# Shared expert units between logits and experts, expert loads behind the last attention, transposes half by DMA

## The diff under test

The attention's transposes go half by DMA from round 0 on. The eight expert loads that were issued ahead of the attention's rounds are issued behind them, five ahead of the store of the normed rows and three behind it; the last two stand behind the store of the expert weights of the tokens. Shared unit 0 runs ahead of the rank products and unit 1 ahead of the first count. The counts and comparisons of the second set of 16 experts move from the experts' units into the shared ones, the comparisons of the third set ahead of the first expert unit. ScalarE's first two silu go ahead of the exponential of the weights.

```diff
-        PLACES_AT = (1, 3, 5)
+        PLACES_AT = (1, 3)
-        DMA_FROM = 24
+        DMA_FROM = 0
...
-            for i in range(EARLY):
-                sp.dma_start(slots[i], experts[i]).then_inc(S(f"slot{i // 2}"), 16)
-
-            for n in range(DMA_FROM, NT * EH):
+            def load(first, end):
+                for i in range(first, end):
+                    sp.dma_start(slots[i], experts[i]).then_inc(S(f"slot{i // 2}"), 16)
+
+            for n in range(NT * EH):
                 sp.wait_ge(S("E_u"), n + 1)
-                sp.wait_ge(S("E_oP"), n - NU + 1)
+                if n >= NU:
+                    sp.wait_ge(S("E_oP"), n - NU + 1)
                 sp.dma_start_transpose(e_uT[:, n % NU, ON_PE:NT, :],
                                        e_u[:, n % NU, ON_PE * P:]).then_inc(S(f"E_uD{n % NU}"), 16)
 
+            sp.wait_ge(S("E_wp"), 2)
+            load(0, 5)
             sp.wait_ge(S("ln_row"), NT * LNS)
             h_rows = h_dram.rearrange("(t p) d -> p t d", p=P)
             sp.dma_start(h_rows[:, :, 0:D], hrow[:]).then_inc(S("h_out"), 16)
-            for i in range(EARLY, SLOTS):
-                sp.dma_start(slots[i], experts[i]).then_inc(S(f"slot{i // 2}"), 16)
+            load(5, EARLY)
             sp.wait_ge(S("F_wG"), 1)
             sp.dma_start(h_rows[:, :, D:D + NE], f_wG).then_inc(S("h_out"), 16)
+            load(EARLY, SLOTS)
...
+            def shared(n):
+
+                turn_hidden(n)
+                if n + 2 < NT:
+                    pe.wait_ge(S("F_hh"), n + 1)
+                    shared_up(n + 2, n + 2)
+                if n >= 1:
+                    shared_down(n - 1, n - 1)
+
+            pe.wait_ge(S("shd_in"), 16)
             for t in range(2):
                 shared_up(t, t)
+            pe.wait_ge(S("F_df"), 1)
+            shared(0)
             pe.wait_ge(S("F_mask"), 1)
...
-            pe.wait_ge(S("F_df"), 1)
+            shared(1)
             places(0, range(1))
-            for n, (kind, g) in enumerate(units):
+            for n in range(2, NT):
+                if n == NT - 1:
+                    x_turn(0, n)
+                    up(NT)
+                    pe.wait_ge(S("F_xgT"), 1)
+                shared(n)
+                if n == 3:
+                    places(0, range(1, 4))
+                if n == 5:
+                    places(1)
+            for g in range(NG):
+                n = NT + g
                 for g1 in gathered_at(n):
                     x_turn(g1, n)
-                if 0 < n < len(units) - 1:
+                if g + 1 < NG:
                     up(n + 1)
...
+                if g in PLACES_AT:
+                    pe.wait_ge(S("F_y"), g)
+                    places(PLACES_AT.index(g) + 2)
...
             compare(0, range(NT), range(4))
-            hidden(0)
+            hidden(2)
             tokens(0, range(1))
-            hidden(1)
             compare(0, half[0], range(4, QE))
-            hidden(2)
+            hidden(3)
             compare(0, half[1], range(4, QE))
-            hidden(3)
+            hidden(4)
             tokens(0, range(1, 4))
-            for n in range(4, NT):
-                hidden(n)
+            compare(1, half[0])
+            hidden(5)
+            compare(1, half[1])
+            hidden(6)
+            tokens(1)
+            hidden(7)
+            compare(2, half[0])
+            compare(2, half[1])
             dve.wait_ge(S("F_num"), 2)
...
             place_weights(0)
-            compare(1, half[0])
...
                 if g in PLACES_AT:
-                    tokens(PLACES_AT.index(g) + 1)
+                    tokens(PLACES_AT.index(g) + 2)
                 if g + 1 < NG:
                     place_weights(g + 1)
-                if g < 5:
-                    compare((g + 3) // 2, half[(g + 1) % 2])
+                if g in (1, 2):
+                    compare(3, half[g - 1])
```

More of the change, by code:

```diff
@@ L934, in shared_up @@
                 i.then_inc(S("F_upP"), 1)
[L936 to L955, removed]
             def turn_hidden(n):
@@ L976, in shared_down, with places @@
                    skip_group_check=True).then_inc(S("F_shP"), 1)
+            def shared(n):
[6 more added lines that the diff above has]
+            pe.wait_ge(S("shd_in"), 16)
+            for t in range(2):
+                shared_up(t, t)
+            pe.wait_ge(S("F_df"), 1)
+            shared(0)
+            pe.wait_ge(S("F_mask"), 1)
+            pe.wait_ge(S("F_cb"), 2)
+            for a in range(NT):
+                for b in range(a + 1):
+                    i = mm(bank(3)[:, 64 * a:64 * a + 64], f_oneb if b < a else f_utb, f_mask[:, b, :],
+                           b == 0, b == a)
+            i.then_inc(S("F_lgP"), 1)
+            def places(q, groups=range(4)):
+                pe.wait_ge(S("F_cmp"), 1 if groups.stop == 1 else 2 * (q + 1) + 1)
+                for g in groups:
+                    for t in range(NT):
+                        i = mm(bank(3)[:, 2 * (4 * q + g):2 * (4 * q + g) + 1],
+                               f_cmp[:, q % 2, t, 4 * g:4 * g + 4, :].rearrange("p e c -> p (e c)"), f_oneb[:, 0:1],
+                               t == 0, t == NT - 1)
+                i.then_inc(S("F_tokP"), 1)
             def x_turn(g, turned):
@@ L1002, in experts_down @@
                     pe.wait_ge(S("F_y"), g)
-                pe.wait_ge(S("F_toki"), 2 + sum(g >= at for at in PLACES_AT))
+                pe.wait_ge(S("F_toki"), 3 + sum(g >= at for at in PLACES_AT))
                 b = n % 2
@@ L1034, in up @@
                     pe.wait_ge(S("F_hh"), n - 1)
-                (experts_up if units[n][0] == "experts" else shared_up)(n, units[n][1])
-            pe.wait_ge(S("F_df"), 1)
+                experts_up(n, units[n][1])
+            shared(1)
             places(0, range(1))
-            for n, (kind, g) in enumerate(units):
+            for n in range(2, NT):
[10 more added lines that the diff above has]
+                n = NT + g
                 for g1 in gathered_at(n):
                     x_turn(g1, n)
-                if 0 < n < len(units) - 1:
+                if g + 1 < NG:
                     up(n + 1)
@@ L1046, in _ @@
                 turn_hidden(n)
[L1047 to L1058, removed]
+                if g == 0:
+                    shared_down(NT - 1, NT - 1)
+                if g in PLACES_AT:
+                    pe.wait_ge(S("F_y"), g)
+                    places(PLACES_AT.index(g) + 2)
+                if g >= 2:
+                    to_tokens(g - 2)
+                pe.wait_ge(S("F_hT"), n + 1)
+                experts_down(n, g)
             for g in (NG - 2, NG - 1):
@@ L1260, in _ @@
             norm_T(5)
-            act.wait_ge(S("F_df"), 1)
-            act.activation(f_wG, f_wG, ACT.Exp).then_inc(S("F_ex"), 1)
             def x_T(g):
@@ L1286, in _ @@
                 act.activation(sg[:, n % 2, :], bank(n % 2)[:, 0:HID], ACT.Silu).then_inc(S("F_silu"), 1)
+                if n == 1:
+                    act.wait_ge(S("F_df"), 1)
+                    act.activation(f_wG, f_wG, ACT.Exp).then_inc(S("F_ex"), 1)
                 if 1 <= n <= NT:
@@ L1717, in _, with hidden @@
             dve.memset(f_oneb, 1.0).then_inc(S("F_cb"), 1)
+            def hidden(n):
+                dve.wait_ge(S("F_silu"), n + 1)
+                if n >= 2:
+                    dve.wait_ge(S("F_hTP"), n - 1)
+                b = bank(n % 2)
+                i = dve.tensor_tensor(hg[:, n % 2, 0:HID], sg[:, n % 2, :], b[:, HID:2 * HID], ALU.mult)
+                if units[n][0] == "experts":
+                    i = dve.tensor_tensor(hg[:, n % 2, HID:D], sg[:, n % 2, P:HID], b[:, HID + P:2 * HID], ALU.mult)
+                i.then_inc(S("F_hh"), 1)
             dve.wait_ge(S("F_lgP"), 1)
@@ L1728, in _ @@
             link(dve.tensor_copy(ixf[:], ix[:]))
+            hidden(0)
             with nc.allow_low_precision("zeros and ones"):
@@ L1734, in _ @@
                 dve.tensor_tensor(f_mask, f_oh2[:, :, 0, :], f_oh2[:, :, 1, :], ALU.add).then_inc(S("F_mask"), 1)
+            hidden(1)
             dve.wait_ge(S("F_ex"), 1)
@@ L1742, in _ @@
                               ALU.mult).then_inc(S("F_wG"), 1)
[L1744 to L1753, removed]
             def hidden_T(n):
```

## The computation

```python
q, k, v = _fq_sym(q), _fq_sym(k), _fq_sym(v)         # 16 heads of 16
attn = _fq_unsigned(softmax(q @ k.T))                # 1024 x 1024 for each head
x = x + (attn @ v) @ Wp + bp
xf = _layernorm(x)
top_vals, top_idx = top_k(xf @ w_router.T, 4)        # of 64 experts
w_tok = softmax(top_vals)
tok_ec = the first 32 tokens of each expert, in order of token number
y = (silu(x_ec @ w_gate) * (x_ec @ w_up)) @ w_down   # 32 x 256 for each expert
combined.at[tok_ec].add(y * w_ec)
combined += (silu(xf @ w_sh_gate) * (xf @ w_sh_up)) @ w_sh_down
x = x + combined
```

## Where the time went without the edit

| | before |
|---|---|
| time, median of 3 runs (lowest to highest) | 691.26 us (690.36 to 691.62) |
| profiled execution: own time, span of the trace | 691.34 us, 689.5 us |
| TensorE matmul (PE) busy | 557.2 us, 81% |
| TensorE weight load (PEld) busy | 350.4 us, 51% |
| VectorE (DVE) busy | 492.4 us, 71% |
| ScalarE (ACT) busy | 385.8 us, 56% |
| GpSimd (POOL) busy | 133.2 us, 19% |
| DMA | 67.52 MB, mean 98 GB/s |

### One profiled run, no edit

How to read it: one execution, slowest core, us unless ns; L and a number is a source line. 1 busy time by engine, 2 the same in 40 slices (tenths; PEclk the granted TensorE clock), 3 DMA queues, 4 the chain that set the end, 5 groups by cost and what they waited for, 6 DMA issues and landing times.

```text
span 689.5 us, 14714 instructions
## 1 busy us (share of the span) xinstructions
PE 557.2 (81%) x5717; PEld 350.4 (51%) x5717; DVE 492.4 (71%) x979; ACT 385.8 (56%) x731; POOL 133.2 (19%) x212
## 2 busy tenths in 40 slices
PE   3977889979799598965787776777777589699997
PEld 3334557646677464664444333333336454365555
DVE  4283553476588878679799999999993754584554
ACT  2135555825766464366799999999993312111110
POOL 1051223015200580030111111111110011241100
PEclk9998999999899899989699999999998879899999
DMA  6700000030000000000762545555551511799931
GB/s 219 252 1 1 1 1 1 2 122 1 1 3 5 1 0 1 0 1 1 300 250 32 93 93 91 95 93 95 92 96 28 199 27 29 303 348 395 416 165 62
DMA packets 71043, 67.52 MB, mean 98 GB/s; under 512 B 60992, under 2 KB 65600, under 8 KB 66496
## 3 DMA queue, kind: packets, MB, share of 16 engines
q1 hardware_dynamic: 70208, 63.97, 30.3%
q0 software_dynamic: 768, 2.62, 1.2%
HBM read 50.58 MB, written 2.36 MB: 77 GB/s over the span
## 4 chain that ended last, share of the span: by engine, by line
PE 52%; DVE 18%; issue 12%; ACT 9%; DMA 5%; POOL 4%; SPq 0%; ACTq 0%; DVEq 0%; POOLq 0%
PE ps L490 40%; ACT ar L1248 4%; DMA ar<-ar 3%; DVE ar L1675 3%; PE ps L498 3%; PE ps L872 2%; PE ps L585 2%; ACT ar L329 2%; ACT ar L1066 2%; DVE ar L331 2%; POOL ar L411 1%; DMA ar<-in_ctx 1%; DVE ar L1396 1%; PE ps L723 1%; PE ps L985 1%
## 5 line engine op out<-in xcount | busy, mean ns | idle before, releaser
L490 PE MATMUL ps<-ar 128*128 128x16 f16 (+11 forms) x3932 | 330.3, 288 | 74.8 <-ACT ar L329 30.3
L490 PEld LDWEIGHTS ps<-ar 128*128 128x128 f16 (+4 forms) x3932 | 183.7, 127 | 194.3 <-issue 92.6
L1675 DVE TENSOR_REDUCE ar<-ps 128x1 f32<-128x1024 f32 x128 | 154.6, 1222 | 5.1 <-PE ps L490 3.8
L1248 ACT ACTIVATE ar<-ps,ar 128x1024 uint16<-128x1024 f32 x128 | 153.7, 1202 | 7.0 <-POOL ar L466 3.0
L1066 ACT ACTIVATE ar<-ps 128x512 f32<-128x512 f32 (+3 forms) x88 | 49.9, 604 | 37.7 <-PE ps L916 9.7
L466 POOL TENSOR_SCALAR ar<-ar 128x1 f32<-128x1 f32 x128 | 33.9, 265 | 173.5 <-DVE ar L1675 173.5
L1112 ACT ACTIVATE ar<-ps,ar 128x128 f32<-128x128 f32 x128 | 34.7, 383 | 41.1 <-DVE ar L1422 41.1
L872 PE MATMUL ps<-idb,ar 128*128 128x128 bf16 x608 | 55.7, 221 | 1.5 <-ACT ar L1248 1.5
L1422 DVE TENSOR_REDUCE ar<-ps 128x8 f32<-128x1024 f32 x16 | 19.6, 1225 | 41.9 <-PE ps L490 41.9
L482 POOL DMA_INDIRECT ar<-h_dram,toki x16 | 23.6, 1474 | 92.9 <-DVE pw L1803 60.8
L1066 ACT ACTIVATE ar<-ps,pw 128x256 f32<-128x256 f32 x16 | 7.6, 473 | 60.6 <-PE ps L490 60.6
(11 more groups left out here) (193 smaller groups left out, 772.1 us busy)
## 6 DMA issues: line engine op xcount, KB each, us to landing
ar<-in_experts SPq DMA_DIRECT2D x23, 1152.0 KB, 8.8
W<-in_experts SPq DMA_DIRECT2D x6, 1152.0 KB, 10.2
ctx_place<-in_experts SPq DMA_DIRECT2D x3, 1152.0 KB, 11.2
W<-in_w SPq DMA_DIRECT2D x1, 3264.0 KB, 12.9
ar<-in_factors SPq DMA_DIRECT2D x1, 2048.0 KB, 8.0
ar<-ar SPq DMA_TRANSPOSE x104, 2.5
xs<-in_x SPq DMA_DIRECT2D x1, 1024.0 KB, 5.6
ar<-in_ctx SPq DMA_DIRECT2D x1, 1024.0 KB, 8.5
```

The lines of the kernel that those rows point to most:

```text
L490: return pe.matmul(o, l, r, start=start, stop=stop, **kw)
L1248: act.activation(e_u[:, n % NU, :], bank(2 * (n % 3), 2), ACT.Exp, bias=e_bi[:, n:n + 1], scale=e_sq[:, t, h:h + 1], accum_out=e_sum[:, n: ...
L1675: dve.tensor_reduce(e_nm[:, n:n + 1], bank(2 * (n % 3), 2), AX.X, ALU.max, negate=True).then_inc(S("E_nm"), 1)
```

## A guess before measuring

Limits: ScalarE and VectorE in the last attention, VectorE's ranking behind the logits, TensorE in the expert stage, with waits for token numbers and a gather. Savings of 2 + 3 + 5 = 10 us; likeliest 681.5 us, range 677 to 687.

## On the chip

New time over old: 0.9834, so faster.

| | before | after |
|---|---|---|
| time, median of 4 runs each (lowest to highest) | 690.81 us (689.98 to 691.62) | 679.01 us (676.77 to 683.10) |
| ratio to before, 95% interval | | 0.9834 [0.9805, 0.9862] |
| profiled execution: own time, span of the trace | 691.34 us, 689.5 us | 676.77 us, 675.0 us |

What follows compares the result with a forecast made beforehand.

Steps and rivals of the forecast that it cites:

- the ranking term: Behind the logits, up to the first expert rows: about two shared units move into VectorE's ranking, less charges; 3 us saved.
- The attention's 2 us: Last attention: first 24 rounds, half turned by DMA, each save 0.08 to 0.11 us, about 2 us.
- The first charge: In the ranking: the first count is delayed by standing behind shared unit 1; no separate size, within the net 3 us.
- Expert units: Expert stage: fifth gather goes out some 10 us earlier, saving 3.8 us wait and 1.3 to 1.6 us slow clock; 5 us.
- slow clock that goes: Expert stage: the up product behind the gather wait, 2.72 instead of 1.43 us, speeds up; 1.3 to 1.6 us saved.
- The slower side: Between attention and experts: eight loads delay stored rows and gathers, comparisons delay the first expert unit; 695 us, chance 0.06.

## Review

### Why the prediction was right in its total, and where a step was off

**Main cause.** The time fell from 690.8 to 679.0 us, 681.5 was forecast. The new order of the feed-forward carries it: with that alone, and the attention and its loads as before, the kernel took 680.96 us, which is 9.85 us of the 11.8. TensorE now does two shared units while VectorE ranks the experts, and the token numbers of the second set of experts are ready before the expert units begin.

**How much of the total was luck.** The forecast was 10 us: 2 from the attention, 3 from the ranking and 5 from the expert units. The order of the feed-forward alone, forecast at 3 + 5 = 8 us, gave 9.85, since the ranking term was too small. The attention's 2 us did not show when made alone. In the total these two misses partly cancel.

**Ranking and shared units: forecast 3 us, measured 5.6 (mis-sized).** From the first count (the products that give the first token numbers) to the first expert rows turned, TensorE took 20.1 us before and 14.5 after. The forecast took two units of 2.8 us off, and then charged the first count for standing behind unit 1, and the stretch for 1 us of counts and two comparisons that come forward. The first charge was wrong: in the trace after, the count at 552.1 waits for VectorE's comparison, from 550.8 to 552.0, and unit 1 fits into that wait; the stretch up to the count grew by 0.2 us only. The forecast also left out the clock here. Before, the granted clock was at 0.50 around the first count, and the rank products took 2.10 us; after, it was at 1.00 and they took 1.22. With the two units put back behind the count this stretch took 20.3 us; with products that nobody reads in their place, 18.7. So, in one trace of each, the clock is worth 1.6 us and the moved work about 4.2.

**Expert units: forecast 5 us, measured 4.9; the parts differ.** The fifth gather, which fetches token rows from DRAM ahead of the third expert unit, was issued at 590.9 before, 4.9 us ahead of its use; after, it went out at 571.8 and TensorE did not wait for it. This wait was forecast at 3.8 us plus 1.3 to 1.6 of slow clock behind it. Measured up to the fifth gather's rows: 3.0 us, since the down product after the 1.75 us wait for token numbers, which stays as forecast, now runs slowly, at 2.09 instead of 1.21 us. Behind it come 1.1 us, as the up product took 1.66 us instead of 2.72; but with the order of the feed-forward alone it took 2.72 again, so this gain, which was forecast as slow clock that goes, is not shown to belong to the order. Another 0.8, not forecast, come from counts that moved out of the unit at which the last set was counted. With the second set's token numbers put back among the expert units the wait was there again, at 2.0 us, and the stretches together were 3.7 us longer.

**Attention: forecast 2 us; the rounds are shorter, but the time alone does not show it.** From the first exponential to the last, the trace before has 183.9 us and that after 181.0. These 2.9 us are somewhat more than 24 rounds at 0.08 to 0.11 us give (1.9 to 2.6). Behind it 0.6 us go back: the wait for the last transpose before the last product with values grew from 0.94 to 1.91 us. Holding the expert loads until that product was done left it at 2.00 us, so the loads are not its cause. But with the attention's part alone the kernel took 691.24 us against 690.81, a ratio of 1.0003 [0.9982, 1.0024]: this term failed as a term of the time, when made alone. Beside the new order it is open: the whole change lies 2.0 us below the order alone in the medians (679.01 and 680.96 us), but the intervals of their ratios to before overlap (0.9805 to 0.9862 and 0.9835 to 0.9883). Why the 2 to 3 us of the traces do not come out at the end is not settled. One candidate is the clock: two of the six traces of kernels with this attention (the change and five variants) have the lower level for about 10 us instead of 3 to 4 ahead of the logits (worked out from the granted clock in windows of 2 us), and the stretch from the last norm of values to the logits took them 25.5 us instead of 21.1 to 22.6; and in the trace with the attention's part alone, unchanged code ahead of it took 4.4 us more than before, with the clock at 0.58 in a busy stretch. One trace of each kernel cannot say how often this happens, nor whether the change has a part in it.

**The slower side.** The stored rows and gathers were feared to stand behind the expert loads. The loads kept DMA full behind the attention (426 GB/s in 520 to 528 us), the first gather went out at 553.9, behind the store of the weights, and TensorE did not wait at 566.6 for its rows. VectorE's comparisons held up one shared unit by 0.5 us, and no expert unit.

### What to carry to other kernels

Where one engine runs a long chain and another waits for it, look for work that is ready at that moment and fits into the wait with its whole length; that it stands in front of a step on the chain costs little so long as another engine ends that step's wait (0.2 us here). An index that a gather needs should be made early enough for the gather's whole time, here 4.0 and 4.9 us in two traces, and not in the unit that uses it. A stage that is shorter in a trace need not be a shorter run: measure each part of a change alone.

### What was not expected of the hardware

- TensorE's clock fell at different places in executions of the same code. In the first attention, untouched by all these kernels, the trace before shows 0.83 in 100 to 110 us, that with the attention's part alone 0.76, that after 1.00, each with 8.4 us of 10 busy. The Trainium skill, TensorE: Matmul & The Clock Gate, Part 1, says that the slow products at a start vary from run to run with the phase of the activity monitor; here it is a fall in the middle of work that varies, and times of one kernel lie up to 6.3 us apart.
- Products that nobody reads, done while TensorE waited for the ranking, made the work behind it shorter: 18.7 us from the first count to the first expert rows instead of 20.3, one trace each.
- The last DMA transpose of the attention kept TensorE waiting 1.9 to 2.5 us in all six traces of kernels with every round half by DMA, and 0.94 us in the two traces where the first 24 rounds go over PSUM, though the last rounds are the same in all. Loads behind it are not the reason: held back, they left the wait at 2.00 us. The traces show one thing that goes with it. In all six, a packet of the instruction queue (q8, 0.02 MB) moved while that transpose was on its way, and it took 3.4 to 4.0 us from issue to landing; in the other two no such packet fell there, and it took 2.44 us. No run was made to move the packet, so this is not shown to be the cause.
